# A decoder block of eight sequences on one core: operands turned on the host instead of on TensorE, and three hand-made step orders instead of one

## The chip, the core and the metric

The kernel runs on one core of one Trainium2 chip. The metric is the device time of one launch in microseconds, from first to last instruction of the program; smaller is better. All times below are in microseconds unless ns is written.

## What is computed

The input is x, 8 sequences of 256 tokens of 512 numbers, and a context ctx of the same shape. Three sub-layers follow one another, each on a normalised x and each added back to x:

```python
x = x + mamba_mixer(layernorm(x))     # in_proj 512 -> 2240, conv of 4 taps, chunked scan, gate, out_proj 1024 -> 512
x = x + causal_attention(layernorm(x), ctx, ctx)   # 16 heads of 32; keys and values are ctx itself, no projections
x = x + bit_ffn(layernorm(x))         # 512 -> 2048 -> 512, weights replaced by sign(w) * mean(|w|), activations rounded to 8 bits
```

The mixer is the longest part. With 64 heads of 16 columns, a state of 64 and chunks of 64 tokens it computes, for each head, y = (C B^T * exp(segsum(dt A))) (x dt) within a chunk and the carried state between chunks, then y * silu(gate), an RMS norm whose weight is folded into the output projection, and the projection. The mixer computes in float32, the feed-forward part with bf16 operands that hold small integers and signs. The weight scales of the feed-forward part are means of |w| over all of w1 and all of w2, so they need every weight once before the first use.

## The kernel before

One batch b (one sequence) goes through three parts. "E" is the early part of the mixer: layer norm (`ln_a`, `ln_b`), turning the normalised input on TensorE (`xT`), the projection of B, C and dt (`bcdt`) and the start of the softplus (`soft_a`). "M" is the mixer proper: four `xs` projections, each followed by a `conv` and a silu, four `gate_in` projections, `tok` and `gram`, and then for each of four groups of 16 heads `turn_xs`, `xdt`, `xdec`, `D` (diagonal blocks, L651), `F` (states, L637 to L641), `combine` and `y`; at the end `sum` and two `out` projections (L726). "R" is the rest: attention and the feed-forward part of the same batch. "L" is only the store of the second half of the result.

A software pipeline runs these for different batches at once. Iteration i does E of batch i+1, M of batch i, R of batch i-1 and L of batch i-2. Iterations -1, 0, 1 and 2 are written out, iterations 3 to 6 are a hardware loop and 7, 8 and 9 are written out again. In iteration -1 only E of batch 0 exists, in iteration 0 only M of batch 0 and E of batch 1, in iteration 8 only R of batch 7 and a store, in iteration 9 the last store.

What each engine does, and in which order, is written by hand in five lists, `PE_ORDER`, `DVE_ORDER`, `ACT_ORDER`, `POOL_ORDER` and `SP_ORDER` (L33 to L92). One list serves all iterations; entries whose batch does not exist are left out. Each engine works strictly down its list, so a step that waits holds up everything behind it on its engine. Three rings of PSUM banks connect the engines: psM (3 banks, mixer), psR (4 banks, rest) and psO (1 bank, attention output). The bank of a use follows from its place in `PE_ORDER`, and a bank is taken again only when its last reader has drained it.

The first work of all is making the weights. The SP queue issues 14 small loads of vectors (8 of them for D, L484), then 18 loads of in_proj in blocks of 128 rows, with the load of x[0] after the fourth (L493). TensorE turns each block (L573), and VectorE multiplies it by the norm weight into winT (L833). Only when all 18 are done does E of batch 0 begin. The weights w1, w2 and out_proj are made during iteration 0, in "W" steps `prep` of four pieces each, laid out over the same lists: 32 pieces of w1 and w2 are loaded into eight slots in the tiles hb and att, VectorE sums |w| (L852), ScalarE takes the sign (L1174), TensorE turns it (L593) and ScalarE copies it to w1T or w2T (L1179); 8 pieces of out_proj are turned (L604) and multiplied by the norm weight on VectorE (L857). A slot is loaded again when it has been read.

In R, `turn_in` (L782) turns on TensorE first the context, which gives the keys kT, and then the queries q; ScalarE copies all four banks to SBUF (L1275). Then come `score` for pairs of heads (L742), `max` on VectorE, `aexp` on ScalarE, `turn_p` (L750), `evac_p`, `vals` (L760), `turn_o` (L770), `half` on VectorE. The feed-forward part works in two halves t = 0 and 1 of 128 tokens, each through a serial chain: `quant_a`, `quant_b`, `quant`, `quant_c`, `turn_q` (L798), `ffn_in` (L804 on TensorE, L1091 on VectorE into the one tile hb), `gelu`, `gelu_sq` (L1313), `requant_a`, `requant_b`, `requant`, `requant_c` (L1113, L1116), `ffn_out` (L812 turns, L1325 copies, L819 multiplies), `store`. hb may be filled for t = 1 only after `requant_c` of t = 0 has read it. In one iteration `PE_ORDER` has turn_q 0, ffn_in 0, ffn_out 0, turn_q 1, ffn_in 1, and at the very end ffn_out 1.

The mixer reads the cumulative sums back from DRAM, spread over partitions, in eight pieces into the three slots of lring (L525): piece k+3 can be loaded only when `D` has read piece k. A piece is subtracted on GpSimd (`sub`, L1385), clamped on VectorE (`arg`, L988), exponentiated on ScalarE (`exp`, L1267) and multiplied on VectorE (`lm`, L887).

## Time and profile before

| | us |
|---|---|
| median of 3 runs | 1121.73 |
| lowest, highest | 1120.76, 1128.03 |
| the profiled execution, whole | 1120.73 |
| the profiled execution, span of its instructions | 1119.0 |
| TensorE busy | 939.9 (84%) |
| VectorE busy | 783.9 (70%) |
| ScalarE busy | 739.7 (66%) |
| GpSimd busy | 351.4 (31%) |
| mean granted TensorE clock | 0.925 of full speed |

The span is what the trace covers; 1.7 of the profiled execution's time lies outside of it. A busy share is a mean over stages with different limits, so the stages have to be looked at one by one.

### The profile page before, as it was taken

Reading aid. Unit: us, or ns where it says so; the run is one execution under the profiler, and the core shown is the slowest. Engines: PE = TensorE matmul, PEld = TensorE weight load, DVE = VectorE, ACT = ScalarE, POOL = GpSimd, SP = SyncE. Lnnn points to the kernel's source line nnn. Section 1 sums busy time; section 2 is a strip of 40 time slices with the busy share of each in tenths; the row PEclk is TensorE's granted clock in tenths of the full one; section 3 lists DMA queues with packets and bytes.
Section 4 is the critical chain, followed back from the end, with each engine's and each line's share of the span. In section 5 each row is a group of like instructions: output and inputs, shape, how many; then the busy total and the mean of one; then the engine's idle time right before and its main releaser. Section 6 shows DMA issues by size and latency. Waiting matters only on the chain. (4 is left out here: it accounts for less than half of the span.)

```text
span 1119.0 us, 20479 instructions
## 1 busy us (share of the span) xinstructions
PE 939.9 (84%) x7082; PEld 638.3 (57%) x7082; DVE 783.9 (70%) x1637; ACT 739.7 (66%) x1550; POOL 351.4 (31%) x293
## 2 busy tenths in 40 slices
PE   3776799979997899879997999879996999878835
PEld 2565557635774467544774567544874577544412
DVE  3686746796768776885869676885769775883264
ACT  0468438774887568775787568765787578765643
POOL 1034402462037303451056303551056303640010
PEclk9899799989999899989998899989998999889867
DMA  5456303210212103210312003210312002310000
GB/s 168 176 153 189 114 1 78 60 36 29 60 47 66 41 1 78 77 39 21 79 38 67 29 3 78 76 40 20 79 38 67 29 4 57 77 58 10 1 1 19
DMA packets 33096, 64.46 MB, mean 58 GB/s; under 512 B 11040, under 2 KB 11040, under 8 KB 32864
## 3 DMA queue, kind: packets, MB, share of 16 engines
q1 hardware_dynamic: 32992, 63.10, 20.1%
q8 instruction: 63, 1.03, 0.4%
...
## 5 line engine op out<-in xcount | busy, mean ns | idle before, releaser
L613 PE MATMUL psM<-xT,winT 128*128 128x256 f32 (+1 forms) x1152 | 267.1, 385 | 10.6 <-ACT xT L1186 6.2
L613 PEld LDWEIGHTS psM<-xT,winT 128*128 128x128 f32 (+1 forms) x1152 | 210.7, 188 | 50.6 <-issue 8.6
L1385 POOL TENSOR_TENSOR lring<-lring,tokc 128x1024 f32<-128x1024 f32 x64 | 134.6, 2103 | 293.3 <-ACT tokc L1233 255.3
L1283 ACT ACTIVATE prob<-psR,nb 128x128 f32<-128x128 f32 (+1 forms) x256 | 104.3, 423 | 28.3 <-DVE nb L1134 21.2
L726 PE MATMUL psM<-woutT,gs 128*128 128x512 f32 x256 | 113.2, 595 | 0.4 <-issue 0.4
L876 DVE SCALAR_TENSOR_TENSOR xs<-psM,cw,xs 128x255 f32<-128x255 f32 (+2 forms) x192 | 83.3, 476 | 9.9 <-ACT xs L1203 7.4
L1374 POOL TENSOR_TENSOR pt<-pt,minus_half 128x1 f32<-128x1 f32 (+1 forms) x40 | 26.0, 649 | 204.2 <-DVE pt L1047 92.7
L887 DVE TENSOR_TENSOR lring<-lring,gramd 128x1024 f32<-128x1024 f32 x64 | 82.9, 1307 | 9.9 <-ACT lring L1267 9.6
L988 DVE TENSOR_SCALAR lring<-lring 128x1024 f32<-128x1024 f32 x64 | 46.7, 730 | 61.1 <-POOL lring L1385 59.9
L1267 ACT ACTIVATE lring<-lring 128x1024 f32<-128x1024 f32 x64 | 68.4, 1069 | 29.6 <-DVE lring L988 29.2
L819 PE MATMUL psR<-w2T,q2T 128*128 128x512 bf16 x256 | 75.0, 459 | 8.8 <-ACT q2T L1325 8.8
L651 PE MATMUL psM<-xbd,lring 128*64 128x32 f32 x2048 | 68.2, 226 | 14.9 <-DVE lring L887 14.8
L726 PEld LDWEIGHTS psM<-woutT,gs 128*128 128x128 f32 x256 | 47.9, 190 | 55.0 <-issue 54.0
L651 PEld LDWEIGHTS psM<-xbd,lring 128*64 128x64 f32 x2048 | 64.8, 142 | 24.8 <-issue 16.5
L1400 POOL TENSOR_TENSOR xdec<-xdt,toke 64x512 f32<-64x512 f32 x32 | 42.6, 1332 | 97.4 <-PE psM L641 84.5
L804 PE MATMUL psR<-w1T,q1T 128*128 128x512 bf16 x256 | 71.4, 443 | 1.4 <-ACT q1T L1299 1.4
L750 PE MATMUL psR<-ident,prob 128*128 128x128 f32 x384 | 60.0, 289 | 7.3 <-ACT prob L1283 7.1
L1411 POOL TENSOR_TENSOR gs<-xs,gs 128x512 f32<-128x512 f32 x32 | 43.3, 1353 | 64.5 <-DVE xs L908 26.8
L812 PE MATMUL psR<-ident,q 128*128 128x128 bf16 x256 | 23.9, 256 | 45.4 <-DVE q L1116 45.4
L1320 ACT ACTIVATE hb<-hb,magic_col,pt 128x1024 f32<-128x1024 f32 x32 | 38.0, 1233 | 35.9 <-DVE pt L1037 35.9
L742 PE MATMUL psR<-kq 32*128 32x128 f32 (+1 forms) x512 | 60.6, 355 | 0.0
L750 PEld LDWEIGHTS psR<-ident,prob 128*128 128x128 f32 x384 | 44.8, 146 | 23.0 <-ACT prob L1283 13.9
...
## 6 DMA issues: line engine op xcount, KB each, us to landing
lring<-cum_rows SPq DMA_DIRECT2D x128, 256.0 KB, 4.4
...
x_in<-in_x_dram SPq DMA_DIRECT2D x8, 512.0 KB, 6.7
...
cx<-in_ctx_dram SPq DMA_DIRECT2D x8, 512.0 KB, 3.7
...
```

The costliest lines, as they stand in the source:

```text
L613: ins = pe.matmul(ps[0:n, T * j:T * j + T], winT[:, k, c0:c0 + n], xT[:, k, :], start=(k == 0), stop=(k == KH - 1))
L651: ins = pe.matmul(ps[64 * a:64 * a + 64, :].rearrange("p (c n) -> p c n", c=2)[:, :, HP * h:HP * h + HP], lring[:, (NT * g + a) % NR, CH * ...
L726: ins = pe.matmul(ps[:, :], gs[:, k, P * n:P * n + P], woutT[:, k, :], start=(k == 0), stop=(k == CT - 1))
L742: ins = pe.matmul(R.tile(("S", h))[:, o:o + P * (t + 1)], qT[r:r + AD, k, P * t:P * t + P], kT[r:r + AD, k, 0:P * (t + 1)], start=False, s ...
L750: ins = pe.transpose(ps[:, P * n:P * n + P], prob[:, h % 2, P * n:P * n + P], ident[:, :])
L804: ins = pe.matmul(ps[:, :], q1T[:, k, :], w1T[:, k, 512 * n:512 * n + 512], start=(k == 0), stop=(k == KH - 1))
L819: ins = pe.matmul(ps[:, :], q2T[:, k, :], w2T[:, k, :], start=(k == 0), stop=(k == KI - 1))
L876: last = v.scalar_tensor_tensor(out=acc[:, j, d:T], in0=ps[:, T * j:T * j + T - d], scalar=cw[:, kt, TAPS - 1 - d:TAPS - d], in1=acc[:, j, ...
L887: v.tensor_tensor(t, t, gramd[:, a, :].unsqueeze(1).to_broadcast([P, HG, CH]), ALU.mult).then_inc(lm_ready.sem, 1)
L1267: a_.activation(t, t, ACT.Exp).then_inc(exp_ready.sem, 1)
L1283: i = a_.activation(prob[:, h % 2, P * t:P * t + P * (t + 1)], ps[:, P * t:P * t + P * (t + 1)], ACT.Exp, bias=nb[:, h, t:t + 1], scale=1. ...
L1385: g_.tensor_tensor(t, t, tokc[:, a, HG * g:HG * g + HG].unsqueeze(2).to_broadcast([P, HG, CH]), ALU.subtract).then_inc(diff_ready.sem, 1)
```

## The change

The host hands over winT, woutT, w1T, w2T and ctxT already turned and in the layout of the tiles, and all small vectors in one array. The step orders become three: HEAD for iterations -1 and 0, BODY for 1 to 7, TAIL for 8 and 9. In parts:

1. The start. SP issues x[0] first, then one load of all vectors, nine loads of winT straight into the tile (`WIN`: the 192 columns of B, C and dt, then four groups of 256 for xs, four of 256 for gate), then eight weight pieces. The 18 turnings on TensorE and the multiplications on VectorE are gone; GpSimd multiplies winT by the norm weight in place, one instruction for each of the nine parts (`V win`), in HEAD order ln, win 0 to 6, wout 0, win 7, win 8, and each projection of batch 0 waits for its part.
2. The W steps. ScalarE writes the signs directly to w1T and w2T. The 32 copies (L1179), the turnings of the signs (L593) and of out_proj (L604) and VectorE's multiplications (L857) are gone; GpSimd multiplies four parts of woutT. The sums of |w| stay. The two row broadcasts of the biases are issued last in iteration 0.
3. The keys. kT is loaded from DRAM by SP in every iteration (`load_kT`, 512 KB, waiting for the last `score` of the batch before), the first `score` waits for it; the 8 turnings of the context and 2 of the 4 copies are gone, and two uses of psR with them. The wait for the context itself moves from `turn_in` to the first `vals`.
4. `xs` 0 on TensorE and `conv` 0 on ScalarE become E steps, done at the end of the iteration before. The residual `xr` takes one pass over the data instead of two.
5. The store of half 0 is issued by SP one iteration later (`L store 0`); VectorE's half of it stays an R step.
6. The rings count banks by iteration, so that every iteration can have its own order.

```diff
-PE_ORDER = (
-     ("R", "vals", 3), ("R", "turn_o", 1), ("M", "D", 1),
-     ("M", "F", 1), ("M", "turn_xs", 2), ("R", "turn_q", 0), ("W", "prep", 5), ("M", "y", 1), ("R", "ffn_in", 0),
-     ("W", "prep", 6), ("M", "turn_xs", 3), ("M", "F", 2), ("M", "D", 2), ("W", "prep", 7), ("M", "F", 3),
-     ("W", "prep", 8), ("R", "ffn_out", 0), ("M", "y", 2), ("M", "D", 3), ("R", "turn_q", 1), ("M", "y", 3),
...
+PE_HEAD = (
+    [("M", "gate_in", 0), ("M", "xs", 1), ("M", "gate_in", 1), ("M", "gram", 0), ("M", "xs", 2), ("M", "xs", 3),
+     ("R", "turn_p", 7), ("M", "tok", 0), ("R", "score", 2), ("R", "score", 6), ("M", "gate_in", 2),
+     ("R", "turn_p", 5), ("R", "score", 4), ("M", "gate_in", 3), ("M", "turn_xs", 0), ("M", "D", 0),
...
+PE_BODY = (
+    [("R", "turn_in", 0), ("M", "xs", 1), ("R", "score", 0), ("M", "xs", 2), ("R", "score", 1),
...
+     ("R", "turn_p", 5), ("R", "score", 6), ("M", "turn_xs", 1), ("R", "score", 7), ("R", "vals", 2),
+     ("R", "turn_p", 6), ("M", "gate_in", 3), ("R", "turn_p", 7), ("M", "y", 0), ("M", "turn_xs", 2),
+     ("R", "vals", 3), ("R", "turn_o", 1), ("M", "D", 1), ("M", "F", 1), ("R", "turn_q", 0), ("M", "turn_xs", 3),
+     ("R", "ffn_in", 0), ("M", "y", 1), ("M", "F", 2), ("M", "D", 2), ("R", "ffn_out", 0), ("M", "y", 2),
+     ("M", "F", 3), ("M", "D", 3), ("R", "turn_q", 1), ("M", "y", 3), ("R", "ffn_in", 1), ("M", "out", 0),
+     ("M", "sum", 0), ("M", "out", 1), ("E", "xT", 0), ("E", "bcdt", 0), ("R", "ffn_out", 1), ("E", "xs", 0)])
...
+PE_TAIL = (
...
+     ("R", "vals", 3), ("E", "xT", 0), ("R", "turn_o", 1), ("R", "turn_q", 0), ("R", "ffn_in", 0),
+     ("M", "turn_xs", 0), ("R", "turn_q", 1), ("R", "ffn_in", 1), ("W", "prep_end", 0), ("M", "D", 2),
+     ("M", "F", 3), ("E", "bcdt", 0), ("R", "ffn_out", 0), ("M", "out", 1), ("R", "ffn_out", 1), ("M", "tok", 0),
...
+DVE_TAIL = (
...
+     ("R", "requant_a", 0), ("M", "arg", 3), ("M", "conv", 1), ("M", "y", 3), ("W", "prep_end", 0),
+     ("R", "quant_b", 1), ("M", "lm", 1), ("R", "quant_c", 1), ("M", "sum", 0), ("R", "requant_b", 0),
+     ("W", "prep", 2), ("R", "requant_c", 0), ("M", "conv", 0), ("R", "ffn_in", 1), ("W", "prep", 5),
...
+ACT_BODY = (
...
+     ("R", "aexp", 7), ("M", "exp", 3), ("R", "evac_p", 7), ("M", "xbd", 1), ("M", "gate_copy", 3),
+     ("R", "evac_o", 3), ("M", "silu_xs", 3), ("M", "silu_gates", 0), ("R", "quant", 0), ("R", "turn_q", 0),
...
+SP_BODY = (
+    [("W", "wout", 2), ("V", "wout", 0), ("W", "prep", 1), ("L", "store", 0), ("W", "wout", 1), ("W", "prep", 3),
+     ("R", "load", 0), ("L", "store", 1), ("R", "load_kT", 0), ("W", "prep", 5), ("W", "prep", 4),
...
+            sp.dma_start(x_in[:, :, :], x[0].rearrange("(t p) h -> p t h", p=P)).then_inc(x_loaded.sem, 16)
+            sp.dma_start(vec[:, :], vectors).then_inc(consts_loaded, 16)
+            for j, (c, n) in enumerate(WIN):
+                sp.dma_start(winT[:, :, c:c + n], win_in[:, :, c:c + n]).then_inc(win_loaded[j], 16)
...
+                if step == "load_kT":
+                    R.wait_filled(sp, b - 1, ("S", AH - 1))
+                    sp.dma_start(kT[:, :, :], ctxT[b]).then_inc(kT_loaded.sem, 16)
...
+                    a_.activation(w1T[:, r, 512 * c:512 * c + 512] if kind == "w1" else w2T[:, r, :], stage_s(k),
+                                  ACT.Sign).then_inc(signed, 1)
...
+                    t = winT[:, :, c:c + m]
+                    g_.tensor_tensor(t, t, lnw.unsqueeze(2).to_broadcast([P, KH, m]), ALU.mult).then_inc(win_ready, 1)
```

## Rows read from the trace of the kernel before

**Rows 1.** Windows by stage: stretch, length, busy (PE, PEld, DVE, ACT, POOL), clock, DMA, GB/s

```profile
0.00:39.84 39.84, 14.92 (x88) 11.10 (x89) 18.89 (x35) 5.85 (x10) 5.93 (x22) 0.94 0.67 223
39.84:160.50 120.66, 95.21 (x711) 70.85 (x711) 76.06 (x144) 67.48 (x116) 37.33 (x28) 0.91 0.38 112
160.50:284.80 124.30, 110.95 (x859) 75.58 (x858) 93.99 (x199) 89.65 (x189) 43.72 (x35) 0.96 0.17 46
1024.00:1064.00 40.00, 29.53 (x217) 17.65 (x215) 10.87 (x22) 24.69 (x89) 0.00 (x0) 0.81 0.02 7
1064.00:1119.00 55.00, 24.25 (x104) 11.05 (x104) 28.74 (x70) 23.36 (x37) 4.81 (x6) 0.71 0.03 10
```

**Rows 2.** Timeline of the start: start us, us, engine, line, operation, idle before

```profile
6.72 0.10 POOL L1366 MEMSET minus_half<- 128x1 f32 x1
12.76 0.96 SPq L493 DMA_DIRECT2D x_in<-in_x_dram  x1
...
32.40 1.28 DVE L917 BATCH_NORM_STATS2 st<-x_in 128x6 f32<-128x512 f32 x2
...
39.84 13.51 PE L613 MATMUL psM<-xT,winT 128*128 128x256 f32 x48 [0.77 <-ACT xT L1186]
```

**Rows 3.** Window of the in_proj loads, last column GB/s

```profile
16.00:24.00 8.00, 6.35 (x34) 5.20 (x35) 4.88 (x8) 0.41 (x2) 0.00 (x0) 1.00 1.05 400
```

**Rows 4.** One source line: GpSimd's product of 128x1024, ns min/median/max

```profile
L1385 POOL TENSOR_TENSOR lring<-lring,tokc x64: 1899/1902/2766, 70.8 to 991.8; 128x1024 f32<-128x1024 f32 x64
```

**Rows 5.** Timeline of iteration 0: the ring of pieces, and the first steps after it

```profile
93.15 4.38 POOL L1385 TENSOR_TENSOR lring<-lring,tokc 128x1024 f32<-128x1024 f32 x2 [2.24 <-DMA lring<-cum_rows]
...
98.77 2.84 PE L651 MATMUL psM<-xbd,lring 128*64 128x32 f32 x64 [3.65 <-DVE lring L887]
...
106.26 1.90 POOL L1385 TENSOR_TENSOR lring<-lring,tokc 128x1024 f32<-128x1024 f32 x1 [5.53 <-DVE xdt L1017]
...
116.35 2.26 PE L651 MATMUL psM<-xbd,lring 128*64 128x32 f32 x64 [0.52 <-DVE lring L887]
...
160.01 1.09 PE L782 MATMUL psR<-ident,cx 128*128 128x128 f32 x8
```

**Rows 6.** Timeline of TensorE at the end of one loop iteration

```profile
657.72 1.09 PE L782 MATMUL psR<-ident,cx 128*128 128x128 f32 x8 [1.31 <-issue]
...
659.52 3.62 PE L613 MATMUL psM<-xT,winT 128*128 128x256 f32 x16
```

**Rows 7.** DMA issues: KB each, us to landing

```profile
cx<-in_ctx_dram SPq DMA_DIRECT2D x8, 512.0 KB, 3.7
```

**Rows 8.** Waits of TensorE from 160.5 to 1024: total, times, longest

```profile
PE psR L812 <- DVE q L1116: 25.7, 14, 3.6
PE psR L798 <- DVE qb L1082: 18.6, 7, 3.0
```

**Rows 9.** Timeline of TensorE in the second half of one loop iteration

```profile
588.71 0.66 PE L770 MATMUL psO<-ident,att 128*128 128x128 f32 x4 [0.72 <-ACT att L1293]
...
603.57 0.60 PE L627 MATMUL psM<-ident,xs 128*128 128x128 f32 x4
...
605.02 0.59 PE L641 MATMUL psM<-xdec,gram 128*64 128x256 f32 x2
...
614.20 0.62 PE L812 MATMUL psR<-ident,q 128*128 128x128 bf16 x8 [2.13 <-DVE q L1116]
...
617.14 6.01 PE L819 MATMUL psR<-w2T,q2T 128*128 128x512 bf16 x16 [0.58 <-ACT q2T L1325]
```

**Rows 10.** Window of the same stretch

```profile
586.00:631.00 45.00, 36.25 (x339) 21.85 (x338) 39.24 (x78) 31.21 (x45) 27.56 (x22) 0.81 0.21 59
```

**Rows 11.** Timeline of VectorE in the feed-forward part of iteration 8

```profile
1087.48 0.69 DVE L1116 TENSOR_SCALAR q<-hb 128x1024 bf16<-128x1024 f32 x1
1088.09 0.48 DVE L1070 TENSOR_SCALAR xc<-x,mvp 128x512 f32<-128x512 f32 x1
...
1091.65 0.43 DVE L1082 TENSOR_SCALAR qb<-xc 128x512 bf16<-128x512 f32 x1
...
1096.73 3.26 DVE L1091 SCALAR_TENSOR_TENSOR hb<-psR,pt,b_rows 128x512 f32<-128x512 f32 x4 [1.26 <-PE psR L804]
```

493 lines of the change are left out of this document (224 added, 269 removed), and 181 rows, old and new, of tables (ACT_BODY, ACT_HEAD, ACT_ORDER, ACT_TAIL).

## The prediction

> **What bounds the kernel now.** I read the windows by stage first, since a busy share over the whole launch mixes four regimes [rows 1]. The start takes 39.84 us, and TensorE works 14.92 of them. Iteration 0, in which the mixer runs alone beside the making of the weights, takes 120.66 us with TensorE busy 95.21. One iteration of the loop takes about 124.3 us with TensorE busy 110.95, the other engines well below. Iteration 8, attention and feed-forward of the last sequence alone, takes 95 us, of which TensorE works 54. So the start is bound by loading and turning weights, the two ends by chains of dependent steps, and the long middle mostly by TensorE. From the turning of the context at 160.01 to the same at 657.72 [rows 5, 6] are four iterations, 124.4 us each; seven of them carry about three quarters of the launch. The waits of TensorE say what is left to gain there: 25.7 + 18.6 us over seven iterations are the wait for the requantised activations and for the quantised ones [rows 8], 6.3 us an iteration, both in the feed-forward chain of half 0.
>
> **The start.** Before, SP issues x[0] only at 12.76, layer norm starts at 32.40 and the first projection at 39.84 [rows 2]. After, x[0] is the first load. The constants are made by 6.8 as before (minus_half at 6.72 and 0.1 of length). x[0] was issued within 0.96; its landing lies between the 3.7 of an equally large load [rows 7] and somewhat more behind other loads; with first issue at about 1 it is there at 5 to 8. From layer norm to first projection it took 39.84 - 32.40 = 7.4, a part of it behind sums of |w| that are no longer in that place. I take a start at 7.1 and a projection at 14.5 (from 13 to 16). The gain is 39.84 - 14.5 = 25.3.
>
> Three things could hold this up. The load: x, the vectors and winT are 5.1 MB, and the old loads ran at 400 GB/s [rows 3]: 13 us for all, the first part of winT after 2 to 3. The new ones are runs of 1 KB in place of 2 KB, which no row shows; at half the rate they would take 26 us. The issue: about 1 each, as x[0] took [rows 2], 11 us for eleven. And GpSimd: its product of 1024 columns takes 1.90, up to 2.77 [rows 4]. Part 0 has 768 columns and comes first after the layer norm's root, ready by 12 to 13, in time. The parts that follow come every 2.0 (up to 2.8): part 5, that gate_in 0 waits for, at about 23, when TensorE has done bcdt and xs 0 (3.62 each at full clock [rows 6], 4.5 in the old start, 13.51 for three) at 22 to 23. So GpSimd costs about 1 here, 5 at its slow end, and the chain of the cumulative sums, that runs on VectorE meanwhile, hides most of it.
>
> The row shows GpSimd's product at 1899 ns at its least and 2766 at its most [rows 4]. The Trainium skill, SBUF — State Buffer, section "SBUF: two separate sides", has a rule that speaks against moving products from VectorE to GpSimd: both share one pair of ports under an exclusive lock, and the loser blocks for the whole instruction. By the rule all nine parts could run at the slow end, and gate_in 0 would start 5 late instead of 1, which makes the total 4 more; by the median row it is 1. In the start VectorE has little to do, so I take the median.
>
> **Iteration 0.** Before, 160.01 - 39.84 = 120.2 from first projection to the end [rows 2, 5]. Here the ring of three pieces sets the pace: sub, arg, exp, lm, D, then a reload. Sub at 93.15 leads to D at 98.77, 5.6 later, although D waited 3.65 for it; the next pair goes from 106.26 to 116.35, 10.1, because eight weight pieces stand in between on ScalarE and VectorE [rows 5]. Without the 32 copies and with the pieces spread otherwise I take 4.5 of that away. E's xT moves from the end into a gap of TensorE: about 2.5. VectorE's products for woutT stood before the last gate: 1.5. Against that the last sums of |w| now stand ahead of combine 3, +2.5, and GpSimd's late start +1 less what is hidden. The sum is -7 (from 0 to -20; a list with fewer holes could save much of TensorE's 25 idle us, 120.66 - 95.21 [rows 1]). The loads of this stage, some 17 MB, need 43 us at the 400 GB/s of rows 3 and 76 at the 223 that the old start had on average [rows 1]; either fits. The wait for the biases' rows, now last in the queue, is hidden as long as they land before y 3.
>
> xs 0 is moved, not removed: every iteration ends with the next one's and the last has none, net 0.
>
> **The loop, seven times.** Removed on TensorE: 8 turnings of the context, 1.09 [rows 6], in a dense stretch: -1.05. In return SP loads kT. It is queued behind the store of half 1, which waits for VectorE's L step right after ffn_out 1. From there 0.8 for that step, 0.4 and 0.5 for issues, 3.7 for landing with a second load of the same size in flight [rows 7]: about 5.5. TensorE has xs 0, turn_in and xs 1 before the first score, 3.6 + 1.0 + 3.6 = 8.2 and the 1.3 of the loop's edge [rows 6]. So it is hidden with 4 to spare, and each us beyond these costs 7 to 8 in all. The copies of kT and one pass of xr leave ScalarE and VectorE, which don't bound: 0.
>
> The new order matters more. In the second half the chain of half 0 sets the pace. From turn_o 1 at 588.71 it needs 8.0 to qb; from the end of ffn_in 0 at 603.57 it needs 10.6 to the first turning of q2 at 614.20, and the product starts at 617.14 [rows 9]. Before, TensorE filled these with D 1, F 1, turn_xs 2, y 1 and with turn_xs 3, F 2, D 2, F 3. Now turn_xs 2 stands earlier, y 1 behind ffn_in 0, and F 3 behind ffn_out 0. The filled work falls by about 1.5 at full clock (F, from 604.17 to 605.61), so the wait for q2 grows from 3.6 toward 5 or 6; the work that moves behind costs its own 1.5, and the moved y 1 gives back its own wait and length, 1.4, because it stood between qb and ffn_in 0. One clamp (arg 4) leaves the chain of qb, -0.3, and square 0 enters the chain of q2, +0.6. Before turn_o 1, xbd 1 and gate_copy 3 now stand ahead of evac_o 3 on ScalarE, so its wait of 0.72 [rows 9] grows by 0.6. Together about -0.4 an iteration: -3 for seven. The bounds are wide, for the lists are quite new: from -3.5 (half of the 6.3 of the two waits closed) to +3.5 (the wait for q2 grows by what F 3, F 2 and D 2 took at the low clock), so -25 to +25.
>
> **Iteration 8.** Here ffn_in 1 now comes before ffn_out 0. Before, requant_c 0 ended at 1088.17 (1087.48 + 0.69), quant_b 1 and quant_c 1 took from 1088.09 to 1092.08, and hb was filled for half 1 only from 1096.73, after ffn_out 0 [rows 11]. Now the chain of quant 1 runs ahead of requant_b 0 and holds it up by about 3, partly inside its wait for GpSimd; then hb is filled at once, at about 1091.3: -5.4. The copies for ffn_out 0 stand between gelu_sq 1 and requant 1, where ScalarE waited for its scale, and ffn_out 0 may end 1 late for q2 of half 1: +0.9. Turnings of the context gone, -1.0. Attention keeps its alternation of aexp and turn_p: 0 (from -3 to +1). Sum -5.5 (from -10 to -1).
>
> **The sum**, made against the profiled execution's own 1120.73 (1119.0 and 1.73 outside the span, 1.0 below the median of 1121.73): 1120.73 - 25.3 - 7 - 3 - 5.5 = 1079.9. I give 1080 for the median. From no change a measurement of this kernel can tell about 1%, 11.2 us.
>
> **Rivals.**
> *The loop order closes waits.* If the new lists take 3 us an iteration out of the waits in place of 0.4, the time is 1080 - 7 x 2.6 = 1062. For it: 13 of 124 us are idle on TensorE [rows 1], and the four mixer groups start earlier, so the ring has slack later. Against it: my reading of the order puts less work in the two longest waits, not more.
> *The loop order opens waits.* +3.5 an iteration: 1080 + 7 x 3.5 = 1104. For it: F 3 left the wait for q2.
> *The start is starved.* Runs of 1 KB at half the rate, loads of w1 and w2 behind them, and GpSimd at 2.77: ten or so later in the start and no gain in iteration 0: 1097. Against it: 400 GB/s, and GpSimd idle for most of the start.
> *Slower than before, by TensorE's clock.* In the stretch 586 to 631, where the waits are, the granted clock is 0.81; with the dense front of the loop in, the iteration has 0.96 [rows 1, 10]. Speed is 1.0 or 0.5 (2.4 or 1.2 GHz), so 0.81 of 45 us is 17 us at the low level, at a cost of 8.5. ffn_out 0 after its waits took 6.01 [rows 9]. If the longer wait for q2 keeps the level low through y 2, F 3, D 3, ffn_in 1 and both out, some 25 us of work at full speed, the iteration grows by up to 12. From 5.9 an iteration (41.7 / 7) all gains are eaten, at 7 it is 1080 + 49 = 1129. Against it: those out products follow without a gap, and after 622 the level was high. The Trainium skill, TensorE: Matmul & The Clock Gate, section "Part 1: The HAM clock gate", says that the throttled state is the default and activity releases it; by that rule more idle in one place means more low clock behind it, and the trace agrees (0.81 where the waits are).
>
> **How the numbers follow.** Forecast (loop within 1.5 us an iteration, start as worked out) 0.50, own range 1068 to 1091. Loop shorter 0.23. Loop longer 0.13. Start starved 0.08. Slower by the clock 0.03. No use of the new parts, gains lost elsewhere, 0.03. The last case is within 1% of before. Faster by over 1% is 0.50 + 0.23 + 0.13 + 0.08 = 0.94, less 0.01 for the tail of the longer loop: 0.93; within 1% 0.04; slower 0.03. The range leaves out some 0.1 on each side: 1052 to 1104.
>
> **What would show it.** First projection at 13 to 16 instead of 39.84; turn_in of batch 0 at 125 to 135 instead of 160.01; no L593, L604, L1179; an iteration of 124 +- 1.5 with a longer wait for q2 and no wait of the first score on the load of kT; iteration 8 in 89 to 90. The forecast is wrong if the iteration moves by more than 2, if the projections of iteration 0 wait for GpSimd's products, or if ffn_in 1 of iteration 8 does not start its hb within 4 of requant_c 0.

## The result and the profile after

The changed kernel takes 1108.7 us (median of 4, 1107.8 to 1110.8) against 1121.2 beside it (1120.5 to 1128.0): a ratio of 0.988, 95% interval 0.986 to 0.990. It is faster by 1.2%; forecast were 1080 and a range of 1052 to 1104. The profiled execution has a span of 1107.8.

The first turning of a batch in TensorE's order cuts a launch into parts. "Forecast" puts the terms of the sum on the profile of before (160.0 - 25.3 - 7, 864.0 - 3, 95.0 - 5.5).

```
us                                     before   forecast   after
start, to the first projection           39.8       14.5    15.5
from there to turning q of batch 0      120.2      113.2   127.2
seven iterations                        864.0      861     873.9
from the last turning to the end         95.0       89.5    91.2
```

The rows are those of the profiled executions. Of the 29.6 us between forecast and result in them, 14 lie in iteration 0 (second row), 13 in the loop, 3 in the other two. First the same windows as in [rows 1] (stretch, length, busy of PE, PEld, DVE, ACT, POOL, clock, DMA, GB/s): start, iteration 0, two iterations of the same code, the last stretch.

```profile
0.00:15.54 15.54, 2.20 (x8) 1.43 (x8) 5.59 (x9) 2.86 (x5) 11.57 (x26) 1.00 0.90 285
15.54:142.77 127.23, 87.30 (x570) 64.15 (x571) 82.15 (x146) 60.06 (x94) 58.20 (x38) 0.87 0.45 145
391.06:516.27 125.21, 109.05 (x850) 75.25 (x848) 95.34 (x198) 86.54 (x183) 43.93 (x34) 0.93 0.19 52
644.66:773.33 128.67, 110.88 (x850) 75.78 (x848) 98.87 (x199) 87.04 (x184) 42.83 (x34) 0.92 0.19 51
1016.63:1107.80 91.17, 56.29 (x313) 28.87 (x311) 39.39 (x91) 46.81 (x124) 4.83 (x6) 0.70 0.03 9
```

Iteration 0 has less of TensorE's work than before and lasts longer, at a clock of 0.87, with GpSimd busy 58 us where it was 37. In the loop, one iteration takes 3.5 us more than another of the same instructions, and VectorE is busy 3.5 us more in it. Three iterations, 4 to 6, are of this kind (128.4, 128.7, 128.4); the kernel before had 125.8, 125.6 and 123.2 there. The timeline of the start, against [rows 2]:

```profile
0.83 0.45 SPq L606 DMA_DIRECT2D x_in<-in_x_dram  x1
...
9.88 3.83 DVE L1006 TENSOR_SCALAR xn<-x_in,mv,mt 128x512 f32<-128x512 f32 x2 [1.15 <-POOL mt L1438]
9.92 12.94 POOL L1507 TENSOR_TENSOR winT<-winT,vec 128x768 f32<-128x768 f32 x7
15.54 14.83 PE L696 MATMUL psM<-xT,winT 128*128 128x256 f32 x57 [0.68 <-ACT xT L1250]
27.49 4.11 POOL L1507 TENSOR_TENSOR winT<-winT,vec 128x1024 f32<-128x1024 f32 x2
27.85 2.00 DVE L1031 TENSOR_TENSOR small_dts<-small_dts 64x256 f32<-64x256 f32 x1
39.10 0.42 DVE L1037 TENSOR_TENSOR small_dts<-small_dts 64x256 f32<-64x256 f32 x1 [1.91 <-ACT small_dts L1262]
40.65 1.29 SPq L655 DMA_DIRECT2D cum_rows<-small_dts  x2
```

The load is early and the first projection where I put it. But beside GpSimd's products the two writes of xn take 3.83 us, and a product of 64x256 takes 2.00; L1037, of the same size, takes 0.42 with GpSimd idle. The cumulative sums leave 25.1 us behind the first projection. TensorE itself never waits for one of GpSimd's products up to the turning of q; the second sign of a wrong forecast did not come.

TensorE in iteration 0 waits and is slow; against [rows 5]:

```profile
62.10 2.06 PE L734 MATMUL psM<-xbd,lring 128*64 128x32 f32 x64 [2.41 <-ACT xbd L1316]
...
77.63 1.11 PE L710 MATMUL psM<-ident,xs 128*128 128x128 f32 x4 [11.44 <-DVE ysb L975]
...
95.06 3.40 PE L734 MATMUL psM<-xbd,lring 128*64 128x32 f32 x64 [8.54 <-DVE lring L961]
...
142.77 0.49 PE L868 MATMUL psR<-ident,att 128*128 128x128 f32 x3
```

And its waits in the loop, against [rows 8] (total, times, longest):

```profile
PE psR L900 <- DVE q L1190: 45.4, 14, 6.7
PE psR L884 <- DVE qb L1156: 32.6, 7, 5.7
```

Both waits grew, by 2.8 and 2.0 us an iteration. The rival "the loop order opens waits" had foretold about that much for the first. The experiments show that it is not what costs (e2, e9).

### The profile page after: what moved, and what is told of

It is laid out like the page before. It is cut to its first block and busy times, and to the rows that moved or that the text cites. A ratio compares the mean times of both kernels' runs of the same rounds, so it can differ in the third digit from the quotient of the medians.

```text
span 1107.8 us, 19855 instructions
## 1 busy us (share of the span) xinstructions
PE 904.6 (82%) x6786; PEld 619.2 (56%) x6786; DVE 795.0 (72%) x1611; ACT 712.6 (64%) x1498; POOL 377.9 (34%) x306
## 5 line engine op out<-in xcount | busy, mean ns | idle before, releaser
L1449 POOL TENSOR_TENSOR lring<-lring,tokc 128x1024 f32<-128x1024 f32 x64 | 130.1, 2032 | 351.1 <-DMA lring<-cum_rows 308.4
L734 PE MATMUL psM<-xbd,lring 128*64 128x32 f32 x2048 | 76.7, 231 | 27.8 <-DVE lring L961 25.4
L961 DVE TENSOR_TENSOR lring<-lring,gramd 128x1024 f32<-128x1024 f32 x64 | 92.2, 1443 | 3.8 <-ACT lring L1331 3.6
L734 PEld LDWEIGHTS psM<-xbd,lring 128*64 128x64 f32 x2048 | 73.2, 148 | 35.8 <-issue 20.2
L950 DVE SCALAR_TENSOR_TENSOR xs<-psM,vec,xs 128x255 f32<-128x255 f32 (+2 forms) x192 | 82.7, 476 | 4.0 <-ACT xs L1267 1.0
L1062 DVE TENSOR_SCALAR lring<-lring 128x1024 f32<-128x1024 f32 x64 | 49.5, 774 | 48.3 <-POOL lring L1449 48.3
L1331 ACT ACTIVATE lring<-lring 128x1024 f32<-128x1024 f32 x64 | 67.2, 1061 | 24.8 <-DVE lring L1062 24.3
L907 PE MATMUL psR<-w2T,q2T 128*128 128x512 bf16 x256 | 68.4, 428 | 9.8 <-ACT q2T L1389 9.8
L892 PE MATMUL psR<-w1T,q1T 128*128 128x512 bf16 x256 | 74.3, 456 | 1.4 <-ACT q1T L1363 1.4
L1396 ACT COPY att<-psR 128x384 f32<-128x384 f32 x128 | 56.1, 490 | 15.1 <-PE psR L837 14.5
L1267 ACT ACTIVATE xs<-psM,vec 128x256 f32<-128x256 f32 x64 | 33.2, 578 | 44.9 <-PE psM L696 44.9
L900 PE MATMUL psR<-ident,q 128*128 128x128 bf16 x256 | 23.9, 258 | 45.4 <-DVE q L1190 45.4
```

Of the source, the lines that this page charges most:

```text
L734: ins = pe.matmul(ps[64 * a:64 * a + 64, :].rearrange("p (c n) -> p c n", c=2)[:, :, HP * h:HP * h + HP], lring[:, (NT * g + a) % NR, CH * ...
L892: ins = pe.matmul(ps[:, :], q1T[:, k, :], w1T[:, k, 512 * n:512 * n + 512], start=(k == 0), stop=(k == KH - 1))
L907: ins = pe.matmul(ps[:, :], q2T[:, k, :], w2T[:, k, :], start=(k == 0), stop=(k == KI - 1))
L950: last = v.scalar_tensor_tensor(out=acc[:, j, d:T], in0=ps[:, T * j:T * j + T - d], scalar=cw[:, kt, TAPS - 1 - d:TAPS - d], in1=acc[:, j, ...
L961: v.tensor_tensor(t, t, gramd[:, a, :].unsqueeze(1).to_broadcast([P, HG, CH]), ALU.mult).then_inc(lm_ready.sem, 1)
L1331: a_.activation(t, t, ACT.Exp).then_inc(exp_ready.sem, 1)
```

## The experiments

Each edit is to the changed kernel unless another is named; line numbers shift by a few between them. All were timed beside the kernel before, and ratios are to it. "Turning q" is the first of batch 0 in the profiled execution, "seven" the time from there to the last. The kernel before had medians of 1121.1 to 1123.6 beside them, so a difference of 2 us between two medians of different rows says little by itself.

```
kernel                     median (range), us           ratio (95%)            turning q   seven   rest
(the change)             1108.7 (1107.8 to 1110.8)   0.988 (0.986 to 0.990)     142.8    873.9   91.2
e1_old_loop              1108.9 (1104.4 to 1111.1)   0.987 (0.983 to 0.990)     150.5    866.5   92.4
e2_f3_first              1117.1 (1108.3 to 1123.1)   0.996 (0.993 to 1.000)     144.7    874.9   90.5
e3_hold_sub5             1104.1 (1101.8 to 1105.8)   0.984 (0.981 to 0.987)     145.2    863.9   90.9
e4_head_dve              1112.4 (1108.9 to 1114.2)   0.990 (0.987 to 0.994)     152.4    868.2   91.4
e5_hold_loop             1106.1 (1105.6 to 1107.3)   0.986 (0.984 to 0.988)     148.9    865.1   90.8
e6_keys_on_chip          1105.6 (1101.7 to 1108.6)   0.987 (0.984 to 0.989)     144.9    864.2   90.9
e7_one_column            1098.1 (1097.6 to 1098.6)   0.979 (0.977 to 0.981)     141.9    863.9   91.1
e8_keep_busy             1099.7 (1096.3 to 1102.4)   0.980 (0.977 to 0.983)     144.3    864.2   91.0
e9_old_loop_hold         1104.6 (1099.9 to 1108.6)   0.982 (0.978 to 0.986)     150.8    865.7   90.4
e10_tail_body            1115.4 (1113.4 to 1116.3)   0.993 (0.990 to 0.995)     146.8    863.6  104.2
e11_softplus_first       1104.5 (1102.3 to 1108.1)   0.984 (0.980 to 0.987)     148.1    864.5   91.1
e12_keep_busy_loop       1094.5 (1092.4 to 1095.6)   0.974 (0.971 to 0.977)     144.8    861.1   88.0
e13_short_sums           1097.9 (1093.0 to 1098.4)   0.976 (0.972 to 0.980)     140.3    864.5   91.2
e14_one_column_busy      1092.1 (1091.0 to 1094.4)   0.972 (0.969 to 0.975)     135.1    864.6   91.2
e15_busy_softplus        1096.1 (1094.7 to 1099.7)   0.976 (0.972 to 0.979)     143.2    863.1   88.8
e16_busy_old_loop        1113.5 (1107.3 to 1117.5)   0.991 (0.987 to 0.994)     144.7    878.3   88.9
e17_scale_on_vector      1085.9 (1082.8 to 1087.5)   0.966 (0.963 to 0.969)     138.7    856.1   89.5
e18_no_wout_products     1091.9 (1091.0 to 1092.8)   0.972 (0.969 to 0.975)     135.4    864.3   91.2
```

### The loop

**e1_old_loop**: the lists PE_BODY to SP_BODY in the order of the kernel before.

> Edit: iterations 1 to 7 issue their steps in the order of the kernel before; the layouts, the load of the turned keys, and the orders of the first two and the last two iterations stay as in the changed kernel. In the changed kernel iterations 1 to 7 take 873.9 us from the first turning of q to the last (142.77 to 1016.63), where my sum had 857. Theory A (the new order of the loop is what loses): the loop goes back to the 864.0 us of before less the hidden turn of the keys (0.4 to 1 us an iteration), about 124.3 us an iteration with the three slow ones (128.4 to 128.7) gone, and the time comes to 1089 to 1098 us. Rival B (the loss is in the data layout or the load of the keys, whatever the order): the slow iterations stay near 128.5 us and the time at 1105 to 1112 us.

(The expectations on the loop name 857 for my sum; its own figure is 861, that is 864 less 3.) In the profile the three slow iterations are gone (123.6, 125.4, 125.1), so the seven lose 7.3 us although iteration 1 takes 127.8 in place of 124.7, yet the median is the same, since turning q came 7.7 us later in code that was not touched. B's time with A's iterations: one total cannot settle it.

**e2_f3_first**: in PE_BODY

```
- ("R", "ffn_out", 0), ("M", "y", 2), ("M", "F", 3), ("M", "D", 3)
+ ("M", "F", 3), ("R", "ffn_out", 0), ("M", "y", 2), ("M", "D", 3)
```

> Edit: in the loop, one step of TensorE is put back: F 3 stands ahead of ffn_out 0 again instead of behind it. Theory A (what the new loop loses is TensorE standing idle for q2, 6.3 to 6.7 us an iteration, with F 3's work behind it): the wait on q2 shrinks by 2 to 3 us an iteration, and the time falls by 7 to 15 us, to 1094 to 1102 us. Rival B (the iteration is set elsewhere, by the chain of VectorE from the quantised q2 on, and the wait only moves to another step): within 3 us of 1108.7. Rival C (the loss is VectorE and GpSimd standing in each other's way in iterations 4 to 6): within 3 us too, with the product for qb still at 2.07 us in iteration 4.

The wait for q2 fell by far more than A asked, from 45.4 us to

```profile
PE psR L901 <- DVE q L1191: 14.1, 14, 2.2
```

and there is no gain: 1108.3 to 1123.1, the widest scatter of all, and the seven as long as in the changed kernel (874.9). A is out. The scatter suggests that something else decides from run to run. B and C gave the time within 3 us of 1108.7, and neither had the 8 us that the median rose.

**e3_hold_sub5**: on GpSimd, ahead of piece 5's subtraction

```
+ if n == 5:
+     wait(pool, qb_ready, b - 1, 1)
```

> Edit: one wait is added and nothing taken away: GpSimd's subtraction of piece 5 waits until VectorE has written qb of the first half. In iteration 2 VectorE's write of qb took 0.43 us and GpSimd's subtraction began after it; in iteration 4 the subtraction began 0.11 us ahead of it, the write took 2.07 us, a later product (L961) 2.88 us in place of 1.90, and the iteration 128.7 us in place of 125.2. Theory A (whichever of the two engines begins first holds the other up, and this decides the slow iterations): although a wait is added, the write of qb takes 0.43 us in every iteration, iterations 4 to 6 lose 1.6 to 3.2 us each, and the time falls by 5 to 10 us, to 1099 to 1104 us. Rival B (the slow iterations come from something else, as TensorE's clock or the waits on q2): no change or up to 3 us slower, 1108 to 1112 us.

The trace of the changed kernel behind this test: the timelines of VectorE and GpSimd at one place of iteration 3 and of iteration 5 (the expectation calls them 2 and 4).

```profile
451.04 0.43 DVE L1156 TENSOR_SCALAR qb<-xc 128x512 bf16<-128x512 f32 x1
...
451.19 2.04 POOL L1449 TENSOR_TENSOR lring<-lring,tokc 128x1024 f32<-128x1024 f32 x1 [1.68 <-DMA lring<-cum_rows]
...
455.22 1.90 DVE L961 TENSOR_TENSOR lring<-lring,gramd 128x1024 f32<-128x1024 f32 x1 [0.22 <-ACT lring L1331]
...
704.63 2.07 DVE L1156 TENSOR_SCALAR qb<-xc 128x512 bf16<-128x512 f32 x1
...
704.52 1.90 POOL L1449 TENSOR_TENSOR lring<-lring,tokc 128x1024 f32<-128x1024 f32 x1 [1.42 <-DMA lring<-cum_rows]
...
710.46 2.88 DVE L961 TENSOR_TENSOR lring<-lring,gramd 128x1024 f32<-128x1024 f32 x1 [0.23 <-ACT lring L1331]
```

At 451.04 VectorE begins first and takes 0.43; GpSimd takes 0.14 more than its 1.90. At 704.52 GpSimd begins 0.11 us ahead, and VectorE's 0.43 becomes 2.07, ending 0.28 behind GpSimd. qb is what TensorE waits for, so the whole iteration moves, and with it the start of the next piece. With the wait added, the seven fall from 873.9 to 863.9 us, and iterations 4 to 6 take 125.5, 125.2 and 125.1. A holds for the loop, and a wait made the kernel faster: by 4.6 us of the 5 to 10 of A, since turning q came 2.4 us later. With the new order of the loop, each of the six iterations in which this write lasted 2.06 to 2.16 us (three in the change, two in e2, one in e4) took 128.3 to 129.6 us, and none of the others more than 126.5. In the order of the kernel before it never lasts longer than 0.43, with or without the hold (the kernel before, e1, e9): the reorder brought the two engines onto each other here.

**e5_hold_loop**: as e3, but `if n == 5 and not (isinstance(b, int) and b == 0)`.

> Edit: as e3_hold_sub5, but the wait of the subtraction of piece 5 is left out for batch 0, whose iteration has no qb. Theory A (the wait was worth its 10 us in the loop, and cost iteration 0 nothing or up to 2.4 us): 1100 to 1104 us, each iteration of the loop at 125 us. Rival B (e3's loop without slow iterations was chance): iterations of 128 us are back, 1106 to 1111 us. This kernel is the base of the three that follow.

Again no slow iteration (865.1; the longest is 126.0). By its time it is in B's range, by its iterations A. The duration of L1156 over all 16, min/median/max in ns, in the changed kernel and then in e5:

```profile
L1156 DVE TENSOR_SCALAR qb<-xc x16: 426/427/2094, 203.2 to 1080.4; 128x512 bf16<-128x512 f32 x16
```

```profile
L1156 DVE TENSOR_SCALAR qb<-xc x16: 426/427/429, 209.3 to 1077.5; 128x512 bf16<-128x512 f32 x16
```

The median is only 2.6 us below that of the change, since its turning q came 6.2 us later, by iteration 0's clock (e8 below).

**e9_old_loop_hold**: e1 and e5 together.

> Edit: e1_old_loop (iterations 1 to 7 in the order of the kernel before) with the wait of e5_hold_loop. Theory A (once the two engines no longer stand in each other's way the two orders of the loop are worth the same): iterations 2 to 6 at 124 to 125.5 us, the time within 3 us of e5's 1106. Rival B (my forecast: the old order without the turning of the keys gains 0.4 us an iteration or more over the 124.4 us of before): iterations at 123.5 us or less and the time 1093 to 1101 us. Rival C (the new order is the better one, and the hold was all it lacked): 126 us or more, 1110 us and up.

A: 865.7 for the seven against 865.1, 1104.6 against 1106.1. With the hold in, the two orders of the loop take the same time, although TensorE waits 31 us less for q2 and qb in the old one. First e9, then e5, over the seven:

```profile
PE psR L900 <- DVE q L1190: 26.6, 14, 3.6
PE psR L884 <- DVE qb L1156: 20.2, 7, 3.0
```

```profile
PE psR L900 <- DVE q L1190: 50.5, 14, 7.0
PE psR L884 <- DVE qb L1156: 27.8, 7, 4.0
```

**e6_keys_on_chip**, to e5: `("kT", cx)` is turned ahead of `("qT", q)` again, ScalarE copies it, and the step load_kT goes.

> Edit to e5: the keys are turned on TensorE and copied by ScalarE again, as in the kernel before, and the load of the turned keys goes. Theory A (my sum's 1 us of TensorE an iteration was right, and the new loop spends it elsewhere): 0.7 to 1.3 us an iteration more than e5, the time 6 to 10 us over e5's. Rival B (the turning of the keys was done while TensorE would have waited anyway, so that taking it away is worth nothing): within 2 us of e5.

B: 1105.6 against 1106.1, 864.2 for the seven against 865.1. But e6's trace differs from e5's in one more thing. A step of VectorE on 128x1 that lasts 1.86 to 1.88 us in iterations 3 to 6 of e5 does not in e6 (min/median/max over all 32, first e5, then e6):

```profile
L1111 DVE SCALAR_TENSOR_TENSOR pt<-pt x32: 159/506/1879, 207.4 to 1092.0; 128x1 f32<-128x1 f32 x32
```

```profile
L1109 DVE SCALAR_TENSOR_TENSOR pt<-pt x32: 158/166/875, 203.9 to 1087.2; 128x1 f32<-128x1 f32 x32
```

In iterations 1, 2 and 7, where neither has it, e6 takes 1.8 us more than e5. So the turning of the keys may cost its microsecond and the missing collision may give it back; that it is free is not shown (see e17). Three windows of one iteration, 50 to 87.5 us behind its turning, in e5 and then in e6 (column before the last two: clock):

```profile
573.14:585.64 12.50, 7.28 (x110) 5.46 (x109) 10.41 (x24) 8.59 (x15) 8.25 (x6) 0.89 0.34 85
585.64:598.14 12.50, 9.39 (x92) 5.08 (x91) 12.35 (x22) 12.14 (x21) 8.64 (x7) 0.77 0.07 22
598.14:610.64 12.50, 7.24 (x40) 4.13 (x42) 10.62 (x22) 8.13 (x10) 5.29 (x5) 0.65 0.08 22
```

```profile
568.94:581.44 12.50, 7.32 (x116) 5.61 (x115) 9.68 (x22) 8.58 (x15) 8.52 (x7) 1.00 0.35 85
581.44:593.94 12.50, 9.31 (x96) 5.51 (x95) 11.66 (x23) 12.14 (x21) 9.47 (x8) 0.86 0.06 22
593.94:606.44 12.50, 7.12 (x43) 4.44 (x45) 10.46 (x23) 9.53 (x11) 5.46 (x5) 0.73 0.09 24
```

With the keys' work in, the clock is higher in this stretch. That this pays for the microsecond is a second possibility, not shown either; e12 tries it from the other side.

**e12_keep_busy_loop**, to e8: ahead of the wait for q2, and likewise 14 times ahead of that for qb,

```
+ for _ in range(24):
+     pe.matmul(ps[:, 0:P], ident[:, :], ident[:, :], start=True, stop=True)
```

> Edit to e8_keep_busy (1099.7 us): in every iteration, 24 products of the identity with itself stand ahead of the wait for q2 of the first half (7.0 us long) and 14 ahead of the wait for its qb (4.0 us), into the bank that the next step fills. In e6 1 us more of TensorE's work an iteration cost no time, and the granted clock from 50 to 87 us behind the turning of q was 1.00, 0.86 and 0.73 against 0.89, 0.77 and 0.65 in e5. Theory A (work that TensorE does while it would wait is paid back by the clock of the matmuls behind it): the clock of this stretch stays at 0.95 to 1.00, an iteration falls from 125.2 to 121 to 124 us, and the time to 1078 to 1093 us. Rival B (the stretch is set by VectorE, and a faster TensorE waits longer): the clock rises, iterations stay at 124.5 to 125.5 us, the time within 4 us of e8's. Rival C (the products are themselves late at the lower clock and stand in front of q2): 126 us an iteration and more.

The granted clock over the span rises from 0.922 to 0.966 and the time falls by 5.2 us, of which 3.1 in the seven and 3.0 in the last stretch, where TensorE works 55 of 91 us (the profile of e12 begins the seven 0.5 later). Within the loop it is nearer to B: an iteration of 124.9 where A had 121 to 124. So in the loop a low clock as in [rows 10] goes with the waits and costs little.

**e16_busy_old_loop**: e12 with the loop's order of before.

> Edit: e12_keep_busy_loop with iterations 1 to 7 in the order of the kernel before. Theory A (the two orders are worth the same, as e9 had it against e5): within 3 us of e12's 1094.5. Rival B (with TensorE's clock up, the new order, which keeps F 3 behind ffn_out 0, loses: the old one is 0.5 us or more an iteration shorter): 1086 to 1091 us.

Neither. In that order the wait for q2 is at most 3.6 us (e9), so the same 24 products stand in front of real work: 878.3 for the seven, where e9 had 865.7. This tells nothing of the orders; it shows that such filling must fit its wait.

### The last iterations

**e10_tail_body**, to e5: `PE_ORDER = (PE_HEAD, PE_BODY, PE_BODY)`, and so for the other four engines.

> Edit to e5: the last two iterations use the order of the loop in place of their own. My sum gave their own order 5.5 us; from the last turning of q to the end the kernel before took 95.0 us and the changed one 91.2. Theory A (the order of their own is what gains there): this stretch goes back to 94.5 to 96.5 us and the time rises by 3.5 to 5.5 us over e5. Rival B (the last stretch is shorter because of the keys or of other things): 91 us again, the time within 1.5 us of e5's.

A, and more than it: 104.2 us in place of 90.8, where the kernel before had 95.0. TensorE's waits there, in e10 and then in e5:

```profile
PE psR L900 <- DVE q L1190: 19.8, 4, 9.6
PE psR L884 <- DVE qb L1156: 6.8, 1, 6.8
...
PE psR L822 <- DMA kq<-in_ctxT_dram: 3.3, 1, 3.3
```

```profile
PE psR L884 <- DVE qb L1156: 15.6, 2, 8.8
...
PE psR L907 <- ACT q2T L1389: 5.5, 2, 4.8
```

Its own order has 15.6 + 5.5 us of waits for qb and for the copy where e10 has 19.8 + 6.8 for q2 and qb. In the changed kernel VectorE is done with q2 of half 0 at 1085.44 + 0.69 = 1086.13 and begins hb of half 1 at 1086.17. Counted from the last turning (1016.63, before 1024.03) that is 69.5 us behind it, where [rows 11] has 72.7; q2 of half 0 is ready 69.5 behind it, where it was 64.1. The load of the keys is not hidden in the loop's order: 3.3.

### The start and iteration 0

**e4_head_dve**: in DVE_HEAD

```
- ("W", "prep", 2)
- ("W", "prep", 3), ("E", "ln_b", 0)
...
  ("M", "lm", 2), ("M", "combine", 0),
+ ("W", "prep", 2), ("W", "prep", 3), ("E", "ln_b", 0)
```

> Edit: in VectorE's order of iteration 0 the preparations 2 and 3 and the second part of the next batch's normalisation stand behind combine 0 instead of ahead of lm 2. Theory A (VectorE is the bound of iteration 0 and TensorE's wait of 11.44 us for the combined y is these steps' 9 us): turning q of batch 0 starts at 133 to 136 us instead of 142.8 and the time falls by 7 to 10 us, to 1099 to 1102 us. Rival B (the work is only put off: the sum of VectorE's work up to combine 3 sets the time of iteration 0): turning q starts at 141 to 143 us and the time stays within 2 us of 1108.7.

B or worse: the 11.44 us wait became 9.1, arg 3 came 7.8 later instead, and turning q moved from 142.8 to 152.4, a part of it by the clock (0.80 over the stretch, 0.87 in the change). Only put off.

**e7_one_column**, to e5: `t = winT[:, :, c:c + 1]` in GpSimd's product.

> Edit to e5: GpSimd's nine products of the norm's weight with the input projection cover one column of each group in place of all (the weight is left out of the other columns); signals and waits stay. Theory A (these products, 12.94 us of them from 9.92 us on, hold up VectorE's normalisation and its small operations at the start, and this is why the first cumulative sums left at 40.65 us and not at 33): they leave at 31 to 35 us, and the time falls by 5 to 9 us against e5. Rival B (the first 40 us are set by ScalarE's list, whose preparation 0 and copies stand ahead of the softplus): they leave at 38 to 41 us, within 2.5 us of e5. Rival C (what is won at the start is waited for in iteration 0): they leave early, and the first turning of q moves by less than 2 us.

The two writes of xn take 1.00 us in all, and the first projection starts 2.4 us sooner than e5's 15.53:

```profile
13.16 17.19 PE L696 MATMUL psM<-xT,winT 128*128 128x256 f32 x64 [0.67 <-ACT xT L1250]
```

The sums leave at 37.30 (e5: 40.36), and the time falls by 8.0 us, turning q by 7.0. By the sums' departure it is B's neighbour, by the time A; more is gained than these 3.1 us, and the last two gate projections start only 3.2 us sooner (48.58, e5: 51.79). Some of the rest can be e5's low clock behind them; e14 leaves that out.

**e8_keep_busy**, to e5: in TensorE's mixer, 130 times in all,

```
+ if isinstance(b, int) and (b, step, n) in KEEP:
+     for _ in range(KEEP[b, step, n]):
+         pe.matmul(R.bank[3][:, 0:P], ident[:, :], ident[:, :], start=True, stop=True)
```

> Edit to e5: 130 products of the identity with itself, into a bank that nobody reads before iteration 1, stand in iteration 0 ahead of the steps at which TensorE waits (8 before gate_in 2, 50 before turn_xs 2, 36 before D 2, 20 before the next xT, 10 before D 3, 6 before y 3). In the changed kernel the granted clock was 0.54 from 70 to 80 us and 0.59 to 0.67 from 90 to 120, where the kernel before had 1.00 from 50 to 90; D 2 took 3.40 us against 2.06 for D 0. Theory A (this clock is a part of what iteration 0 lost): the clock stays over 0.9 from 50 to 120, D 2 and D 3 take 2.1 us, and turning q starts 4 to 9 us earlier than in e5; the time falls by as much. Rival B (iteration 0 is set by VectorE and GpSimd, and TensorE's speed only changes its waits): the clock rises, turning q starts within 2 us of e5's.

The time falls by 6.4 us and turning q by 4.7. Two windows of 10 us, in e5 and then in e8 (clock before the last two columns):

```profile
50.00:60.00 10.00, 8.21 (x25) 6.82 (x26) 7.22 (x12) 4.63 (x6) 5.40 (x3) 0.66 1.03 363
...
90.00:100.00 10.00, 2.10 (x13) 1.24 (x13) 4.61 (x6) 5.00 (x8) 8.20 (x6) 0.75 0.75 210
```

```profile
50.00:60.00 10.00, 9.15 (x57) 7.88 (x56) 9.37 (x17) 6.97 (x10) 6.03 (x3) 1.00 1.03 344
...
90.00:100.00 10.00, 9.78 (x134) 9.58 (x133) 7.08 (x9) 2.76 (x5) 9.12 (x5) 1.00 0.52 145
```

In the same untouched code turning q lay between 142.8 and 150.8 over the change, e1, e2, e5, e6, e9 and e10. The changed kernel's own execution, at 142.8, had 1.00 from 50 to 60, and e5, at 148.9, 0.66. With TensorE kept at work it lay between 143.2 and 144.8 (e8, e12, e15, e16). The mean clock from 15 us to the turning goes with it, from 0.87 (the change) down to 0.78 (e5) and 0.77 (e9, at 150.8). So the clock accounts for most of the scatter, and for e5 minus e8; but against the change's own 142.8 the higher clock gives nothing, although D 2 now takes 2.06 us and not 3.40. What holds iteration 0 at this place is seen in VectorE's timeline of e8:

```profile
93.33 0.69 DVE L1066 TENSOR_SCALAR lring<-lring 128x1024 f32<-128x1024 f32 x1 [1.80 <-POOL lring L1455]
...
95.15 2.00 DVE L965 TENSOR_TENSOR lring<-lring,gramd 128x1024 f32<-128x1024 f32 x1 [1.12 <-ACT lring L1335]
```

It waits for GpSimd's subtraction, then for the exponential: the chain of the pieces.

**e13_short_sums**, to e8: `stage_s(k)[:, 0:1]` in VectorE's sums.

> Edit to e8_keep_busy (1099.7 us, turning q at 144.25): VectorE's 32 sums of absolute values for the mean of the weights read one column each in place of 512 (the mean is left out, and with it the right scale of the feed-forward part). They took 2.45 us for each four, 20 us in all from 46 to 115 us. Theory A (VectorE's list is what sets iteration 0, and these sums are the work on it that I had counted as covered): turning q starts 8 to 15 us earlier and the time falls by as much, to 1085 to 1092 us. Rival B (iteration 0 is set by the chain of the pieces, from their transfers over GpSimd's subtraction and the exponentials to D, and the sums fill its waits): turning q moves by less than 4 us, 1096 to 1101 us.

Turning q 3.9 us earlier, the median down by 1.8 only. B: 20 us of work, of which 2 to 4 were on the path. The kernel before makes 28 of the same 32 sums in this stretch, so these 2 to 4 us are no difference between the two kernels by themselves.

**e14_one_column_busy**: e7 and e8 together.

> Edit: e7_one_column and e8_keep_busy together (GpSimd's products of the norm's weight over one column each, the weight left out of the others, and TensorE kept at work in iteration 0). Against e5 (1106.1 us) the one gave 8.0 and the other 6.4 us. Theory A (of e7's 8 us, 3 are the shorter start and the rest is the clock of iteration 0, which e8 mends too): 1095 to 1098 us. Rival B (the two add up, the 8 us being all VectorE's and GpSimd's): 1090 to 1093 us.

B: they add up. Against e8 the median falls by 7.6 us and turning q by 9.1, of which 7.8 are there when the last two gate projections start (46.41, e8: 54.22). GpSimd's products cost this much with the clock kept up too.

**e18_no_wout_products**, to e14: `t = woutT[:, 2 * n:2 * n + 2, 0:1]` in GpSimd's product.

> Edit to e14_one_column_busy (1092.1 us): GpSimd's four products of the second norm's weight and the output projection cover one column each too (that weight is left out of the other columns). In e8 two of them (1.89 and 2.75 us) stood ahead of the subtractions 5 and 6. Theory A (they are on the chain of the pieces of iteration 0): turning q starts 2 to 5 us earlier than e14's 135.1, and the time is 1087 to 1090 us. Rival B (GpSimd has the time for them): within 1.5 us of e14.

B: nothing.

**e11_softplus_first**, to e5: the first ("M", "soft_b", 0) moved up in ACT_HEAD and DVE_HEAD. **e15_busy_softplus**: the same edit to e12.

> Edit to e5: in the first iterations ScalarE's logarithm of the softplus stands right behind the first copy of a gate (before silu, the copies of xs 1 and preparation 0), and VectorE's part behind it stands ahead of conv 1. Theory A (the first cumulative sums left at 40.4 us in e5 because these lists put other work ahead of them): they leave at 34.5 to 37 us, and turning q starts 3 to 5 us earlier, the time 2 to 5 us under e5. Rival B (conv 1, put off, is then late for xs 2 and xs 3, which TensorE waits for): the sums leave as early, but turning q moves by less than 1.5 us.

> Edit: e12_keep_busy_loop (1094.5 us) with e11's order at the start (the softplus first), by which the cumulative sums left 3.2 us earlier. Theory A (with the clock kept up, what is won at the start arrives at the turning of q): 2 to 4 us less than e12, 1090 to 1093 us. Rival B (iteration 0 waits for something that these sums do not release): within 1.5 us of e12.

The sums leave at 37.15 in e11 (40.36 in e5), and turning q moves by 0.8; in e15 it moves by 1.6 and the median rises by 1.7. B in both: with conv 1 put off, TensorE waits 4.1 us for xs where e5 waits 2.4. So an earlier departure of the sums, bought with a later conv 1, is worth next to nothing.

**e17_scale_on_vector**, to e12: in DVE_HEAD `("V", "win", 0)` to `("V", "win", 6)` behind `("E", "ln_b", 0)`, with GpSimd's code; GpSimd keeps parts 7 and 8, behind `wait_ge(win_ready, n)`.

> Edit: e12_keep_busy_loop (1094.5 us) with the first seven products of the norm's weight and the input projection on VectorE, behind its own normalisation and ahead of the softplus, in place of GpSimd. Nothing is left out. VectorE is idle from 13.7 to 23 us in the changed kernel. Theory A (the products cost because GpSimd holds VectorE up while it does them): the normalisation takes 1.0 us in place of 3.8, turning q starts at 136 to 141 us in place of 144.8, and the time is 1086 to 1091 us. Rival B (the products need the transfers, whichever engine does them, and VectorE's softplus now waits for the last of them at 24 us and more): turning q within 2 us of 144.8, 1093 to 1097 us.

A, 1085.9 us: 3.4% under the kernel before, 2.1% under the change. The timeline of VectorE:

```profile
9.85 1.00 DVE L1024 TENSOR_SCALAR xn<-x_in,mv,mt 128x512 f32<-128x512 f32 x2 [1.15 <-POOL mt L1456]
10.77 7.76 DVE L936 TENSOR_TENSOR winT<-winT,vec 128x768 f32<-128x768 f32 x7
```

Seven products take 7.76 us here, against 12.94 on GpSimd, and xn takes its 1.00. Turning q comes 6.1 us sooner than in e12. The seven iterations became 5.0 us shorter as well, which I had not expected, with the same code as in e12. The same place in both, VectorE and GpSimd, e12 first:

```profile
598.55 1.90 POOL L1461 TENSOR_TENSOR lring<-lring,tokc 128x1024 f32<-128x1024 f32 x1
598.58 1.88 DVE L1121 SCALAR_TENSOR_TENSOR pt<-pt 128x1 f32<-128x1 f32 x1 [0.30 <-DVE pt L1120]
```

```profile
591.19 0.17 DVE L1129 SCALAR_TENSOR_TENSOR pt<-pt 128x1 f32<-128x1 f32 x1
...
591.42 1.90 POOL L1469 TENSOR_TENSOR lring<-lring,tokc 128x1024 f32<-128x1024 f32 x1
```

An operation on 128x1, 0.17 us long, takes 1.88 when GpSimd's subtraction began 0.03 us ahead of it. It is the second place of this kind in the loop, and the hold of e3 does not reach it. e12 has it in iterations 3 to 6, at 1.87 to 1.88, and e17 never; all of the 5.0 us lie in these four (123.6 each against 125.0). No run takes this collision away by itself, so that it costs 1.4 us an iteration is likely, not shown.

## Why the prediction failed, step by step

- **First projection at 14.5.** Within its bounds: 15.54, a gain of 24.3 of the 25.3. The load was no bound. In part luck: without GpSimd beside xn it comes at 13.16 (e7, e17), so a step priced 1.3 too long stood against one of 2.4 that was not priced.
- **GpSimd's products cost about 1, "and the chain of the cumulative sums ... hides most of it".** This is the first step that failed. I priced the products by when each part is ready for TensorE, and looked at VectorE as mostly idle. They cost 7 to 9 us up to the turning of q (e7, e14; on VectorE instead, 6.1 in e17), 2.4 of them ahead of the first projection. TensorE never waited for a product itself. What the products lengthen is what VectorE does beside them: xn, which TensorE waits for, and the small steps of the softplus, with conv 1 behind them, which TensorE's projections wait for. I had weighed the Trainium skill's SBUF — State Buffer, section "SBUF: two separate sides", only for the products' own speed and only as 4 us. The same section says that, of an instruction of VectorE with two SBUF inputs and one of GpSimd that reads SBUF, whichever starts first has the pair for the whole instruction and the other "fully blocks". The trace agrees: a product of 64x256 on VectorE took 2.00, where a sum of the same size took 0.42 with GpSimd idle.
- **Iteration 0, 7 us shorter.** The second failure: 7 us longer. That the copies and turnings that left it had been in the waits of the ring of pieces, and not on it, is my reading; no run shows it. Of the 14 us between, GpSimd's products at the start explain 4 to 7 (their 6 to 9 less the 2.4 ahead of the first projection), the products for the output projection 0 (e18). VectorE's sums are worth 2 to 4, of which the forecast had 2.5 for the last ones. The clock moves this stretch by up to 8 us between kernels; in the execution compared it was 0.87, before 0.91. So 7 to 10 us stay open. One candidate is seen and untested: further collisions in this stretch, as xn of batch 1, which took 0.99 in the kernel before and takes here, while GpSimd subtracts from 70.89 to 74.83,

```profile
72.04 3.08 DVE L1006 TENSOR_SCALAR xn<-x_in,mv,mt 128x512 f32<-128x512 f32 x2
```

It is there in e7, e14 and e17 too.

- **xs 0 moved, net 0; the load of the keys hidden in the loop.** Right: no wait of a score on the load; it shows only with e10's order, at the end.
- **The turning of the keys, -1.05 an iteration.** Not confirmed: e6 has a net of 0, but its trace also lacks the collision on 128x1, and where neither has it e6 takes 0.6 more an iteration. What this term is worth stays open between 0 and what I gave it.
- **The new order, +0.65 an iteration, in all -0.4.** As it stands the order cost 7.3 (e1), by the collision of the next term; with the hold in it is worth 0 (e9 against e5), the collision on 128x1 still in it. The wait for q2 grew to 6 and more, as I had read from the order, and it cost nothing: e9 waits 31 us less and takes as long. F 3 ahead of it again took 31 us off the wait and nothing off the time (e2).
- **No term at all for VectorE against GpSimd in the loop.** The third failure, and the largest of the loop: 9 to 10 us (e3, e5) of the 13 missed. I applied the rule to the start alone, where my text had it in hand; the seven iterations have 56 subtractions of 1.90 us beside a chain of short steps of VectorE, and a tenth of a microsecond decides which of the two begins first. An estimate: if the 5.0 us of e17 are the second collision's, the loop without both would take 865.1 - 5.0 = 860, next to my 861.
- **Iteration 8, -5.5.** Right in mechanism, smaller in size: -3.8. hb of half 1 is filled right behind the q2 of half 0, but that q2 came 5.4 us later behind the turning than before, where I had about 3, and so hb came 3.2 sooner and not 5.4.
- **The rivals.** "The loop order opens waits" has nearly the time of the result (1104, measured 1108.7) and its sign (longer waits), but by luck: its mechanism fell with e2, e9 and e12. "The start is starved" had the right place and the wrong cause. The rival by TensorE's clock did not come. The Trainium skill's TensorE: Matmul & The Clock Gate, section "Part 1: The HAM clock gate", has idle time bring the low clock; the trace agrees (0.66 and 0.65 where TensorE waits, 1.00 with filling), but e8 and e12 put its price at 6 and 5 us of 1100, spread over iteration 0, loop and end.
